# Attention scores of 8- and 16-dimension heads: from full-array products on keys in four masked quads to four 64x64 tiles on keys in two column blocks

## The diff under test

The array is used as four tiles of 64 rows by 64 columns. `scores` and the loop of `cs` issue, for each sequence, products over 64 partitions (side k) into 64 partitions of the output (side r), and side k writes bank k. A product of L0_attn, L0_xattn and L1_ffn was 128x128 on 256 columns and becomes four of 64x64 on 128 columns; one of L1_xattn was 128x128 on 512 columns and becomes four of 64x64 on 256 columns. The keys then need two column blocks and not four: `sides` writes the two blocks, each a copy of all 128 partitions multiplied by a column of zeros and ones (`side`), where `spread` copied four quads of 32 partitions into a zeroed tile. In L1_xattn, the keys of all four sequences are written at once where they were written for two at first and for the others after use. Score pieces of the two banks are one piece now, and each bank holds other heads, so the addresses in the decay, in the mask and in the products with the values follow. The orders of all engines (ORDERS) are written anew; their numbers are left out here. `mm` is the product helper, `halves` and `by_side` are views.

```diff
@@ -464,7 +461,7 @@
         O = per_slot("O", [128, T, DIM])
-        D = per_slot("D", [128, TB, 4, 64])
+        D = per_slot("D", [128, TB * 2 * 128])
         stats = per_slot("stats", [128, T, 6])
...
@@ -499,9 +496,9 @@
-        def blocks(ap):
-
-            return ap.rearrange("p (i b l) -> p i b l", i=4, b=2)
+        def by_side(ap):
+
+            return ap.rearrange("p (k b l) -> p k b l", k=2, l=SEQ)
...
@@ -515,6 +512,8 @@
         maskb = [V8[s][:, 768:1024] for s in range(SLOTS)]
+        D64 = [D[s][:, 0:512].rearrange("p (b k l) -> p b k l", b=TB, k=2) for s in range(SLOTS)]
+        D128 = [D[s][:, :].rearrange("p (b k m) -> p b k m", b=TB, k=2) for s in range(SLOTS)]
         KT = [K8[s][:, 0:256] for s in range(SLOTS)]
...
@@ -936,11 +935,10 @@
-            def spread(s, src):
-
-                for i in range(4):
-                    h = slice(32 * i, 32 * i + 32)
-                    last = act.activation(D[s][h, :, i, :], seqs(src[h, :]), ACT.Copy)
+            def sides(dst, src):
+
+                for k in range(2):
+                    last = act.activation(dst[:, :, k, :], src, ACT.Copy, scale=C("side")[:, k:k + 1])
                 return last
...
@@ -959,7 +957,7 @@
                 act.wait_ge(a_k_sum.of(s), a_k_sum.at(n, s, 2))
-                spread(s, QT[s]).then_inc(a_spread.of(s), 1)
+                sides(D64[s], seqs(QT[s])).then_inc(a_spread.of(s), 1)
                 yield "vg"
...
@@ -984,7 +982,7 @@
                 act.wait_ge(a_k_mask.of(s), a_k_mask.at(n, s))
-                spread(s, kmask[s]).then_inc(a_kT.of(s), 1)
+                sides(D64[s], seqs(kmask[s])).then_inc(a_kT.of(s), 1)
                 act.wait_ge(a_v_bias.of(s), a_v_bias.at(n, s))
...
@@ -1041,14 +1039,6 @@
-
-            def spread_keys(s, u):
-
-                for i in range(4):
-                    h = slice(32 * i, 32 * i + 32)
-                    last = act.activation(D[s][h, 2 * (u % 2):2 * (u % 2) + 2, i, :],
-                                          kcat[s][h, u, :].rearrange("p (h m) -> p h m", h=2), ACT.Copy)
-                return last
...
@@ -1092,15 +1082,10 @@
                                ACT.Copy).then_inc(b_cctx.of(s), 1)
-                for u in range(2):
-                    spread_keys(s, u).then_inc(b_tspread.of(s), 1)
+                sides(D128[s], kcat[s]).then_inc(b_tspread.of(s), 1)
                 for u in range(TB):
                     yield from probs_turned(n, s, f"cp{u}", b_p_ps, b_pT, 2 + u, P[s] if u % 2 else PT[s])
-                    if u < TB - 2:
-
-                        act.wait_ge(b_s_ps.of(s), b_s_ps.at(n, s, use=2 + u))
-                        spread_keys(s, u + 2).then_inc(b_tspread.of(s), 1)
                 yield "crt"
...
@@ -1138,8 +1123,6 @@
         def _(dve):
-            for s in range(SLOTS):
-                dve.memset(D[s][:, :, :, :], 0.0)
             dve.wait_ge(s_init, 2)
...
@@ -1203,13 +1186,6 @@
-            def spread(s, src):
-
-                for i in range(4):
-                    h = slice(32 * i, 32 * i + 32)
-                    last = dve.tensor_copy(D[s][h, :, i, :], seqs(src[h, :]))
-                return last
-
...
@@ -1225,8 +1201,8 @@
                     dve.wait_ge(a_st_ps.of(s), a_st_ps.at(n, s, i + 1))
-                    decay = C("decay").rearrange("p (i l) -> p i l", i=4).unsqueeze(2).to_broadcast([128, 4, 2, SEQ])
-                    dve.tensor_tensor(blocks(P[s][:, i, :]), blocks(banks[s][i][:, :]), decay, ALU.mult).then_inc(a_st.of(s), 1)
+                    decay = C("decay")[:, 128 * i:128 * i + 128].rearrange("p (k l) -> p k l", k=2).unsqueeze(2).to_broadcast([128, 2, TB, SEQ])
+                    dve.tensor_tensor(by_side(P[s][:, i, :]), by_side(banks[s][i][:, :]), decay, ALU.mult).then_inc(a_st.of(s), 1)
                 y = banks[s][0][:, 0:NT].rearrange("p (g v) -> p g v", v=16)
...
@@ -1266,9 +1242,9 @@
                     dve.wait_ge(a_s_ps.of(s), a_s_ps.at(n, s, i + 1))
-                    pair_of = lambda ap: ap.rearrange("p (i n) -> p i n", i=4)
-                    st1(dve.scalar_tensor_tensor(pair_of(P[s][:, i, :]), pair_of(banks[s][i][:, :]), 0.25,
-                                                 over(maskb[s][:, 128 * i:128 * i + 128], 4), ALU.mult, ALU.add))
+                    two = lambda ap: ap.rearrange("p (k n) -> p k n", k=2)
+                    st1(dve.scalar_tensor_tensor(two(P[s][:, i, :]), two(banks[s][i][:, :]), 0.25,
+                                                 over(maskb[s], 2), ALU.mult, ALU.add))
                     st1(dve.tensor_reduce(gs[s][:, 0, 8 * i:8 * i + 8], seqs(P[s][:, i, :]), AX.X, ALU.max))
...
@@ -1429,7 +1405,9 @@
                 dve.wait_ge(b_fsum.of(s), b_fsum.at(n, s, 2))
-                spread(s, kf[s]).then_inc(b_spread.of(s), 1)
+                for k in range(2):
+                    ins = dve.tensor_scalar(D64[s][:, :, k, :], seqs(kf[s]), C("side")[:, k:k + 1], None, ALU.mult)
+                ins.then_inc(b_spread.of(s), 1)
                 dve.wait_ge(b_fones.of(s), b_fones.at(n, s))
...
@@ -1492,6 +1470,17 @@
+            def scores(s, lhs, rhs, s_ps):
+
+                for b in range(TB):
+                    for r in range(2):
+                        for k in range(2):
+                            h, n = slice(64 * k, 64 * k + 64), slice(64 * r, 64 * r + 64)
+                            ins = mm(by_side(banks[s][k][n, :])[:, :, b, :], lhs[h, b, r, :], rhs[h, b, :, :],
+                                     start=True, stop=True)
+                            if b == TB - 1 and r == 1:
+                                ins.then_inc(s_ps.of(s), 1)
+
...
@@ -1537,21 +1526,17 @@
                 pe.wait_ge(a_gated.of(s), a_gated.at(n, s))
-                for i in range(BANKS):
-                    if i:
-                        yield part_of("st", i)
-                    for b in range(2):
-                        last = mm(blocks(banks[s][i][:, :])[:, :, b, :], pair[s][:, 2 * i + b, :, :],
-                                  D[s][:, 2 * i + b, :, :], start=True, stop=True)
-                    last.then_inc(a_st_ps.of(s), 1)
-                for t in range(T):
-                    yield part_of("y", t)
-                    pe.wait_ge(a_st.of(s), a_st.at(n, s, t + 1))
-                    for i in range(4):
-                        for b in range(2):
-                            o = 128 * t + 32 * i
-                            last = mm(banks[s][0][64 * b:64 * b + 64, o:o + 32], blocks(P[s][:, t, :])[:, i, b, :],
-                                      vdiag[s][:, 2 * t + b, i, :], start=True, stop=True)
+                scores(s, pair[s], D64[s], a_st_ps)
+                for k in range(2):
+                    yield part_of("y", k)
+                    pe.wait_ge(a_st.of(s), a_st.at(n, s, k + 1))
+                    for t in range(T):
+                        for i in (2 * k, 2 * k + 1):
+                            for b in range(2):
+                                o = 128 * t + 32 * i
+                                last = mm(banks[s][0][64 * b:64 * b + 64, o:o + 32],
+                                          by_side(P[s][:, k, :])[:, i % 2, 2 * t + b, :],
+                                          vdiag[s][:, 2 * t + b, i, :], start=True, stop=True)
                 last.then_inc(a_y_ps.of(s), 1)
...
@@ -1585,26 +1570,23 @@
                 pe.wait_ge(a_q_pair.of(s), a_q_pair.at(n, s))
-                for i in range(BANKS):
-                    if i:
-                        yield part_of("s", i)
-                    for b in range(2):
-                        ins = mm(blocks(banks[s][i][:, :])[:, :, b, :], pair[s][:, 2 * i + b, :, :],
-                                 D[s][:, 2 * i + b, :, :], start=True, stop=True)
-                    ins.then_inc(a_s_ps.of(s), 1)
+                scores(s, pair[s], D64[s], a_s_ps)
                 yield from turn_probs(n, s, "p", a_p, a_p_ps)
-                for t in range(T):
-                    if t:
-                        yield part_of("r", t)
-                    pe.wait_ge(a_pT.of(s), a_pT.at(n, s, t + 1))
-                    for g in range(8):
+                for k, t in ((0, 0), (0, 1), (1, 0), (1, 1)):
+                    if (k, t) == (0, 0):
+                        pe.wait_ge(a_pT.of(s), a_pT.at(n, s, 1))
+                    elif k == 0:
+                        yield "r.1"
+                        pe.wait_ge(a_pT.of(s), a_pT.at(n, s, 2))
+                    for g in range(4 * k, 4 * k + 4):
                         for b in range(2):
-                            h = slice(64 * b, 64 * b + 64)
-                            ins = mm(banks[s][t][h, 17 * g:17 * g + 17], PT[s][h, t, 64 * g:64 * g + 64],
+                            h, at = slice(64 * b, 64 * b + 64), 128 * (2 * (g // 2 % 2) + t) + 64 * (g % 2)
+                            ins = mm(banks[s][t][h, 17 * g:17 * g + 17], PT[s][h, k, at:at + 64],
```

(90 more changed lines are left out.)

## The program it belongs to

```python
# L0_attn: retention, 8 heads of 16
scores = einsum('bhle,bhme->bhlm', Q, K) * D[None]          # decay instead of a softmax
# L0_xattn: 8 heads of 16, 64 keys a sequence
scores = einsum('bthd,bshd->bhts', q, k) / sqrt(16);  attn = softmax(scores masked)
# L0_ffn: mixture of 8 experts, 2 taken
# L1_attn: 16 heads of 64, banded (not touched)
# L1_xattn: 16 heads of 8, 64 own keys and 64 from the context = 128 keys
k = concatenate([extra_k, k], axis=2);  attn = softmax(einsum('bhnd,bhmd->bhnm', q * scale, k))
# L1_ffn: 16 heads of 8, rotary, 64 keys a sequence, then 8 experts with gelu, 512 wide
scores = einsum('bhqd,bhkd->bhqk', q, k) / sqrt(8)
```

## Baseline

| what | value |
|---|---|
| median of the runs | 2049.16 us |
| the profiled execution, its own time | 2044.2 us |
| its span in the trace | 2042.1 us |
| mean granted TensorE clock | 0.97 |
| TensorE products (PE) | 1871.7 us busy, 92%, 18,948 records |
| TensorE weight loads (PEld) | 1526.9 us, 75% |
| VectorE (DVE) | 1269.2 us, 62%, 3,653 |
| ScalarE (ACT) | 1186.0 us, 58%, 2,582 |
| GpSimd (POOL) | 461.5 us, 23% |
| first stage, 0 to 370 us | PE 295.9 us busy, ACT 199.1, DVE 263.7, clock 0.92 |
| 1000 to 1500 us | PE 480.8 us busy, ACT 326.1, DVE 308.1, clock 1.00 |

### Its profile

How to read it: one execution, slowest core, us unless ns; L and a number is a source line. 1 busy time by engine, 2 the same in 40 slices (tenths; PEclk the granted TensorE clock), 3 DMA queues, 4 the chain that set the end, 5 groups by cost and what they waited for, 6 DMA issues and landing times.

```text
span 2042.1 us, 46859 instructions
## 1 busy us (share of the span) xinstructions
PE 1871.7 (92%) x18948; PEld 1526.9 (75%) x18948; DVE 1269.2 (62%) x3653; ACT 1186.0 (58%) x2582; POOL 461.5 (23%) x734
## 2 busy tenths in 40 slices
PE   6888888799999999999999999999999999999996
PEld 5767677677678887777778887767788876677875
DVE  5778677686775454677655546776555367765442
ACT  4555555235767545456777553566675545666752
POOL 6363543021111111112111111111111111111111
PEclk9989899799999899999999999999999999999999
DMA  5101110100001223100022231000222310002232
GB/s 189 53 22 53 34 31 4 39 1 7 12 6 43 79 89 98 47 7 7 7 79 68 78 99 37 7 7 17 68 68 82 97 36 7 7 17 68 76 96 78
DMA packets 130743, 98.12 MB, mean 48 GB/s; under 512 B 19416, under 2 KB 113632, under 8 KB 130272
## 3 DMA queue, kind: packets, MB, share of 16 engines
q1 hardware_dynamic: 130528, 95.13, 15.7%
HBM read 90.91 MB, written 4.19 MB: 47 GB/s over the span
## 4 chain that ended last, share of the span: by engine, by line
PE 59%; ACT 19%; DVE 13%; issue 4%; POOL 3%; DMA 1%; SPq 0%; POOLq 0%; DVEq 0%; ACTq 0%
PE bank L1893 10%; PE bank L1886 9%; PE bank L1505 4%; PE bank L1671 4%; PE bank L1779 4%; PE bank L1746 3%; ACT D L1049 2%; PE bank L1703 2%; PE bank L1679 2%; ACT PT L1131 2%; PE bank L1845 2%; PE bank L1793 2%; ACT P L1033 2%; PE bank L1696 2%; DVE gs L1337 2%
## 5 line engine op out<-in xcount | busy, mean ns | idle before, releaser
L1131 ACT ACTIVATE PT<-bank,cols 128x256 f32<-128x256 f32 x512 | 216.3, 473 | 252.0 <-PE bank L1886 249.5
L1893 PE MATMUL bank<-w2r,PT 128*128 128x128 f32 x2048 | 264.0, 283 | 23.7 <-ACT PT L1131 22.7
L1893 PEld LDWEIGHTS bank<-w2r,PT 128*128 128x128 f32 x2048 | 247.8, 196 | 40.1 <-ACT PT L1131 37.0
L1886 PE MATMUL bank<-XT,w1r 128*128 128x256 f32 x1024 | 269.8, 390 | 1.6 <-DVE R L1326 0.9
L1326 DVE SCALAR_TENSOR_TENSOR R<-bank,gs,R 128x128 f32<-128x128 f32 x480 | 144.5, 343 | 200.6 <-PE bank L1893 181.8
L1337 DVE TENSOR_REDUCE gs<-bank 128x4 f32<-128x512 f32 (+1 forms) x256 | 174.6, 682 | 78.4 <-PE bank L1779 49.8
L1033 ACT ACTIVATE P<-P 128x512 f32<-128x512 f32 x256 | 157.4, 628 | 89.2 <-DVE P L1338 87.2
L820 POOL TENSOR_SCALAR rstd<-mv 128x2 f32<-128x2 f32 x96 | 21.4, 223 | 818.2 <-DVE mv L1155 817.1
L1886 PEld LDWEIGHTS bank<-XT,w1r 128*128 128x128 f32 x1024 | 180.4, 193 | 26.0 <-DVE R L1326 4.1
L1505 PE MATMUL bank<-const,P 128*128 128x128 f32 x1152 | 173.4, 281 | 21.9 <-ACT P L1033 8.6
L1338 DVE TENSOR_TENSOR P<-bank,gs 128x512 f32<-128x512 f32 x256 | 176.9, 691 | 8.8
(11 more groups left out here) (214 smaller groups left out, 3879.2 us busy)
## 6 DMA issues: line engine op xcount, KB each, us to landing
w1r<-in_w SPq DMA_DIRECT2D x128, 256.0 KB, 2.7
w2r<-in_w SPq DMA_DIRECT2D x128, 256.0 KB, 3.1
wb<-in_wb SPq DMA_DIRECT2D x1, 4228.0 KB, 15.3
V<-in_ctxT SPq DMA_DIRECT2D x32, 128.0 KB, 2.3
XT<-in_xT SPq DMA_DIRECT2D x16, 128.0 KB, 2.3
V<-in_mask SPq DMA_DIRECT2D x16, 128.0 KB, 3.3
X<-in_x SPq DMA_DIRECT2D x16, 128.0 KB, 3.2
x_mid<-X SPq DMA_DIRECT2D x16, 128.0 KB, 2.3
```

The source lines that it names most:

```text
L1131: act.activation(PT4[s][:, c, :], half(s, expert_half(e, c)), ACT.Gelu, bias=Col("b1", NC * e + c)).then_inc(b_gelu.of(s), 1)
L1886: mm(half(s, expert_half(e, c)), tile(w1r[e % 2], c), XT[s][:, :], start=True, stop=True).then_inc(b_mup_ps.of(s), 1)
L1893: ins = mm(tile(half(s, expert_half(e, 0)), t), tile(PT4[s][:, c, :], t), w2r[e % 2][:, c, :], start=c == 0, stop=c == NC - 1)
```

## On the chip

The edit saved 2.5% of the run time.

The changed kernel takes 1998.22 us (median; 1994.78 to 2001.14) where the kernel before took 2048.3 us beside it: a ratio of 0.975 (95% interval 0.972 to 0.978), 50 us less. The forecast was 94 us less.

The account below looks back on a forecast made before the run. TensorE was taken to bound the second stage and lead the chain in the first; 80 us of its 96 saved plus 14 us for copies gave 2049 - 94 = 1955 us, range 1920 to 2003 us in 8 of 10 cases.

Parts of the forecast that it names:

- Half the columns, a little more for each record: 96 us less for TensorE.: Score products, both stages: four 64x64 tiles on half the columns cut TensorE's stream from 220 to 124 us.
- Of that, 80 us reach the end.: Of TensorE's 96 us saved, 80 shorten the kernel, since VectorE and ScalarE steps stay and joined score pieces wait.
- The strongest rival: Score tiles do not overlap; 3,072 records stream singly, 440 us for 220, about 2200 us; slower overall got 0.05.
- The fixed orders may fit less well: Engines' fixed instruction orders may suit the changed code less; a reason for loss on the way, no size given.
- 14 us for the copies, mostly beside the chain.: ScalarE's key copies: 80 us less work estimated, mostly beside the chain, so 14 us taken off the time.

## Review

### Why the forecast of 94 us less came out as 50 us less

The gain starts with the four tiles that stream side by side: they take 92 us of work off TensorE. With the products put back on the whole array (each score then adds up two heads; the streamed columns are those of the kernel before), and copies and orders left new, the kernel took 2077.4 us where the changed kernel takes 1998.2: 79 us. With the same tiles but four products of one tile in a row it took 2077.1 us in a single run, as the busy time of the 128-column score products rose from 77.6 to 179.4 us. But the tiles bring this gain only together with the other two parts. With the old quad copies the kernel took 2075.3 us, and with the old orders 2051.8 us, no gain over the 2051.4 us of the kernel before beside it. So no one part carries the 50 us. The forecast of 94 us came out 44 us too high. It let 16 us of TensorE's freed time get lost on the way to the end, and it priced the copies and the orders apart from the tiles. In the traces before and after, 63.5 of the 106.5 us that TensorE's work fell by went back, 41.2 as idle time and 22.3 as a lower clock. The range, 1920 to 2003 us, held by 5 us.

- **"Half the columns, a little more for each record: 96 us less for TensorE."** Right. The work at full clock is TensorE's busy time as it would be at 2.4 GHz. Between the kernel with whole-array products and the changed one it fell by 92 us (1805.5 to 1713.2). Between the kernels before and after it fell by 106 us, but the new orders alone, on the old code, made it 18 us less. Sixteen records of 256 columns passed in 1.02 us, 64 ns each, where the forecast had 58.5; the 128-column ones passed 32 in 1.03 to 1.10 us, 32 to 34 ns each, where it had 31.6. The rate was read from another product of the old kernel that used the same four tiles, 64 records in 1.16 us, and it carried over.
- **"Of that, 80 us reach the end."** This step failed, as it has no one number. Between the profiled executions before and after, 43 of 106 us reached the end. The tiles were worth 79 us beside the new copies, and 24 us beside the quad copies (2099.1 to 2075.3 us, both under the new orders), though TensorE's work fell by 92 and 93 us. That one of these two is the forecast's 80 is luck. The strongest rival, that two sides writing the same partitions in two banks would not overlap and the time would be about 2200 us (220 us more streaming on 2049 would make 2269), fell with the 1.02 us above, where 16 such records one after another would take 3.4. The Trainium skill, "TensorEngine Tiling (Array Packing)", in its Key Properties, has different tiles load and multiply in parallel, and under Gotcha 1 it gives different row tiles different PSUM banks; by that rule, which the change follows, the trace agrees with 1.02 us for those 16 records. No run here wrote both sides into one bank.
- **"The fixed orders may fit less well", with nothing set down for it.** This failed too: it has a size, and its sign hangs on the code. The new orders cost the old code 50 us (2099.1 against 2049.3 us), and the old orders cost the changed code 54 us (2051.8 against 1998.2 us). Along the way old kernel, new orders, new copies, tiles, the steps are +50, -22 and -79 us, which sum to -51. The forecast had 0, -14 and -80, so along this way the 50 us for the orders are what it lacks. Along others they are not: old kernel, new orders, tiles, new copies gives +50, -24 and -77, and with the code changed first under the old orders the steps are about 0 and then -54 for the orders. So the orders are neither a loss nor a gain by themselves, and the 50 us could not be had back by keeping the old ones. Their cost to code that they were not written for is what the runs show in place of the forecast's nothing. The changed code under the best possible order was not measured, nor was tiles alone or copies alone under the old orders.
- **"14 us for the copies, mostly beside the chain."** ScalarE's part was right: the forecast had 80 us less work on it, and its copies went from 130.4 to 50.0 us. What that is worth at the end was set too small, and is not one number: 22 us with the whole-array products and 77 us with the tiles. That TensorE with tiles has less work to cover ScalarE's is the likely reason. In the first 400 us of the kernel with tiles and quad copies, these copies held 7.6% of the chain of waits. Of the 70 us between the spans of that kernel and the changed one, 27 are idle time of TensorE and 47 its low clock (its work differs by 5 the other way).
- **The granted clock was not in the forecast.** From before to after, TensorE's idle time rose from 170.5 to 211.7 us, and what it lost by running at 1.2 GHz from 51.9 to 74.2 us. Together 64 of the 106 us that its work fell by went back in this way. In the kernel with tiles and quad copies, TensorE was busy for only 9.65 of 13.7 us (55.2 to 68.9 us) and was then granted 0.50 for 37.5 us; with the new copies it was busy for 12.11 of the same 13.7 us and kept 1.00 until 102.8 us. The Trainium skill, "TensorE: Matmul & The Clock Gate", in its part on the HAM clock gate, says that activity releases the throttle and that the state follows how busy the engine has lately been. The fall after the emptier stretch agrees. The release does not: from 93.0 to 106.4 us TensorE was busy for all of the 13.40 us and was still granted 0.50, and here the measurement decides.

What stays open is how much of the 41 us of new idle time each unit's chain makes necessary and how much belongs to these orders, since no other full set of orders for the new code was tried that was made for it. Old orders in the first stage alone cost 12 of the 54 us, so the larger part of their cost lies in the second. There each piece of the L1_xattn scores now waits for two evictions, and the old orders let TensorE wait 23.5 us for them where the new ones let it wait 4.3; the rest of that cost has no cause shown.

### What to carry to other kernels

Where a row of masked blocks is paid for in streamed columns, four 64x64 tiles take half of them away, if no run of products stays on one tile; all kernels here also gave each row side its own bank, which was not varied. A product that already runs so in the profile gives the rate of the work, and not what reaches the end. In a kernel whose engines follow fixed interleaved orders, price the change and the orders as one. Here the changed code alone gained nothing, the new orders alone lost 50 us, and both together gained 50. When the busiest engine gets less work, another engine's work beside the chain can come onto it, and the idle time can cost twice, once as itself and once as a lower granted clock.

### What the runs showed of the hardware that was not expected

- Two products in a row on one tile, then the next tile, kept nearly all of the overlap (76.5 us busy for 72.8, at 256 columns). Four in a row lost most of it (179.4 for 77.6, at 128 columns; 32 records in 2.49 us for 1.03, where one after another at 0.84 ns a column would be an estimated 3.4 us). The run lengths and the columns differ together, so the limit is not told apart from the width.
- The low clock can outlast the idle time that came before it: 37.5 us at 0.50 while TensorE was busy for 34.96 of them, the last 13.40 with no gap in its busy time.
- The same cheaper copies were worth 22 us beside whole-array products and 77 us beside tiles, and the tiles 24 us or 79 us by the copies beside them.
- Fourteen activation-table loads of 1.28 us went away with the order of ScalarE's pieces alone (118 to 104), with no change in what it computes.
